# Residual of two attentions added by identity products inside the output projection

## What was changed

The residual of tiles 0 and 1 is put into the projection's PSUM sums by float32 products of the identity with `h`, in place of the four useless products ahead of the last turnings, and that of tiles 2 to 4 between the two halves of the projection; the projection's products add to these sums. The sums of the three pairs of tiles lie in banks 2, 0 and 7 instead of 0, 1 and 2, and useless products of the norms go to bank 1. The additions on VectorE are gone: statistics are taken from PSUM, and ScalarE copies the sums into `h` (`keep_residual`), in the second attention behind its wait for the first factor and ahead of its scaling of tiles 0 and 1. What reads `h` in the norm waits for that copy.

```diff
@@ -286,7 +286,16 @@
             return tensor[:, 2 * k:2 * k + 2, :].rearrange("p t c -> p (t c)")
 
         def bank_sums(k):
+
             return last_out if k == 2 else ps[:, k, 0:2 * EMBED]
+
+        def projected(t):
+
+            return ps[0:rows_of(t), PROJ_BANKS[t // 2], (t % 2) * EMBED:(t % 2 + 1) * EMBED]
+
+        def projected_bank(k):
+
+            return ps[0:rows_of(2 * k), PROJ_BANKS[k], 0:(1 if k == 2 else 2) * EMBED]
 
         def up_bank(unit, part, hf):
 
@@ -626,7 +635,7 @@
             def turn_rows(stage):
 
 
-                stay_busy(BUSY[stage], 3 if stage == 2 else 7)
+                stay_busy(BUSY[stage], (7, 1, 3, 1)[stage])
                 if stage == 0:
                     pe.wait_ge(early_in, 16)
                 for lo, hi, bank in ((0, 3, 3), (3, TILES, 4)):
@@ -643,7 +652,7 @@
                             first.then_inc(turned, 1)
                         rest = pe.transpose(ps[0:REST, bank + 2, at:at + m], n[0:m, t, P:EMBED], ident[0:m, 0:m])
                         if stage == 3 and t in (1, 2):
-                            stay_busy(BUSY_BETWEEN)
+                            stay_busy(BUSY_BETWEEN, 1)
                     rest.then_inc(turned, 1)
 
             def features_ready(stage, hf, k):
@@ -656,15 +665,25 @@
                 if k == 3:
                     pe.wait_ge(x_lo_ready, 4 * stage + 2 + 2 * hf)
 
-            def rows_product(w, chunk_at, ready, signal):
+            def residual_first(layer, tiles, groups_read):
+
+                pe.wait_ge(h_biased, layer + 1)
+                pe.wait_ge(A[layer]["o_ready"], groups_read)
+                for t in tiles:
+                    m = rows_of(t)
+                    mm(projected(t), ident[0:m, 0:m], h[0:m, t, :], t % 2 == 0, False)
+
+            def rows_product(layer, w, chunk_at, ready, signal):
 
                 for t in range(TILES):
+                    if t == 2:
+                        residual_first(layer, range(2, TILES), len(GROUPS) - 1)
                     if t in (0, 2):
                         pe.wait_ge(ready, 2 + t)
                     passes = features(t * P, rows_of(t))
                     for k, (stat, c, part) in enumerate(passes):
                         at = chunk_at[c]
-                        last = mm(token_out(t), stat, w[:, part, at:at + EMBED], k == 0, k == len(passes) - 1)
+                        last = mm(projected(t), stat, w[:, part, at:at + EMBED], False, k == len(passes) - 1)
                     if t % 2 or t == TILES - 1:
                         last.then_inc(signal, 1)
 
@@ -797,12 +816,12 @@
                         turn_outputs(1)
                     if g >= 2:
                         values(g - 2)
-                stay_busy(BUSY_BEFORE_OUTPUTS, 6)
+                residual_first(layer, range(2), len(GROUPS) - 2)
                 turn_outputs(2)
                 turn_outputs(3)
                 if layer == 0:
                     pe.wait_ge(att_lo_ready, 3)
-                rows_product(w, (2 * chunk, 2 * chunk + EMBED), s["ot_lo"], s["proj_done"])
+                rows_product(layer, w, (2 * chunk, 2 * chunk + EMBED), s["ot_lo"], s["proj_done"])
 
             def gates(stage, name, experts):
 
@@ -1117,6 +1136,12 @@
                         at = EARLY_AT["bv"][0] + rest
                         act.activation(dst, src, ACT.Identity, bias=ce[0:m, at:at + 1]).then_inc(s["ot_hi"], 1)
 
+            def keep_residual(layer):
+
+                for k in range(3):
+                    act.wait_ge(stats_ready, TILES * (2 * layer + 1) + min(2 * k + 2, TILES))
+                    copy(bank_of(h, k), projected_bank(k)).then_inc(h_ready, 1)
+
             def keep_rows(layer, experts):
 
                 for hf in range(2):
@@ -1139,6 +1164,7 @@
             act.wait_ge(early_in, 16)
             feature_hi(0)
             attention(0)
+            keep_residual(0)
             feature_hi(1)
             load_table(ACT.Gelu)
             keep_rows(0, EXPERTS0)
@@ -1154,6 +1180,7 @@
             attention(1)
 
             act.wait_ge(factor_ready, 1)
+            keep_residual(1)
             for t in range(2):
                 act.wait_ge(z_ready, t + 1)
                 act.activation(n[:, t, :], n[:, t, :], ACT.Copy, scale=factor[:, t:t + 1]).then_inc(n_scaled, 1)
@@ -1263,8 +1290,13 @@
                 mean, var = moments[:, :, 0], moments[:, :, 1]
 
                 def tile_stats(t):
-                    dve.wait_ge(h_ready, 3 * stage + t // 2 + 1)
-                    dve.bn_stats(stats[:, t, :], h[:, t, :]).then_inc(stats_ready, 1)
+                    if stage % 2:
+                        m = rows_of(t)
+                        dve.wait_ge(A[stage // 2]["proj_done"], t // 2 + 1)
+                        dve.bn_stats(stats[0:m, t, :], projected(t)).then_inc(stats_ready, 1)
+                    else:
+                        dve.wait_ge(h_ready, 3 * stage + t // 2 + 1)
+                        dve.bn_stats(stats[:, t, :], h[:, t, :]).then_inc(stats_ready, 1)
 
                 def tile_moments(t):
                     dve.wait_ge(stats_ready, TILES * stage + t + 1)
@@ -1294,6 +1327,8 @@
                         dve.tensor_scalar(n[:, t, :], n[:, t, :], factor[:, t:t + 1], None, mult).then_inc(n_ready, 1)
                     else:
                         dve.wait_ge(rstd_ready, len(PARTS) * stage + k + 1)
+                        if stage == 1:
+                            dve.wait_ge(h_ready, 3 * stage + k + 1)
                         dve.tensor_scalar(n[:, t, :], h[:, t, :], moments[:, t, 0:1], rstd[:, t:t + 1], sub, mult).then_inc(n_ready, 1)
 
                 add_bank(0)
@@ -1481,14 +1516,8 @@
                         dve.scalar_tensor_tensor(out=dst, in0=src, scalar=ce[0:m, at:at + 1], in1=hi_part, op0=add, op1=sub
                                                  ).then_inc(s["ot_lo"], 1)
 
-            def add_output(layer):
-                def add_bank(k):
-                    if k == 0:
-                        dve.wait_ge(h_biased, layer + 1)
-                    dve.wait_ge(A[layer]["proj_done"], k + 1)
-                    tt(bank_of(h, k), bank_sums(k), bank_of(h, k), add).then_inc(h_ready, 1)
-                return add_bank
-
+            def nothing_to_add(k):
+                pass
 
             dve.memset(h[:, TILES - 1, :], 0.0).then_inc(h_blank, 1)
             for c in range(PATCH_CHUNKS):
@@ -1516,7 +1545,7 @@
             attention(0)
 
 
-            norm(1, add_output(0))
+            norm(1, nothing_to_add)
             feature_lo(1)
 
             def shifted(raw, experts, dst, bias, sem_):
@@ -1645,7 +1674,7 @@
             attention(1)
 
 
-            norm(3, add_output(1))
+            norm(3, nothing_to_add)
             feature_lo(3)
             dve.wait_ge(rstd_ready, len(PARTS) * 4)
             dve.scalar_tensor_tensor(out=shift[:], in0=moments[:, :, 0], scalar=-1.0, in1=rstd[:], op0=mult, op1=mult).then_inc(shift_ready, 1)
@@ -1775,7 +1804,7 @@
 
 BUSY_AT_START = 6
 BUSY = [16, 5, 9, 8]
-BUSY_BEFORE_OUTPUTS = 4
+PROJ_BANKS = [2, 0, 7]
 
 BUSY_BETWEEN = 2
 
```

## What the kernel has to compute

```python
h = concat([cls_tok, patches(x) @ W_proj.T + b_proj])          # 592 x 192
h = h + attention0(layernorm(h))          # ends in  out @ w_proj.T + b_proj
h = h + experts0(layernorm(h))            # best 1 of 4 experts
h = h + local_attention1(layernorm(h))    # ends in  out @ w_proj + b_proj
x = layernorm(h)
h = h + x + experts1(x * rsqrt(mean(x * x) + eps) * scale)     # best 4 of 16 experts
```

## Where the time went without the edit

| | |
|---|---|
| time, median of 3 runs (lowest, highest) | 309.87 us (309.43, 310.24) |
| the profiled execution, its span | 309.24 us, 307.4 us |
| TensorE products busy, share of the span | 295.0 us, 96% |
| VectorE, ScalarE, GpSimd busy | 235.2, 151.4, 120.7 us |
| granted TensorE clock | 1.00 |
| chain that ended last: TensorE, VectorE, ScalarE, GpSimd | 81%, 10%, 3%, 1% |
| VectorE's addition of a bank of sums to h (128x384), of the last tile (80x192) | 0.56 us, 0.32 us |
| statistics of a tile (L1267), mean | 0.34 us |

### Profiler output for the unedited kernel

The page is one execution under the profiler, slowest core; times in us unless marked ns, Lnnn a source line. Parts: engine busy times, 40 slices in busy tenths (PEclk is TensorE's granted clock), DMA queues, the critical chain, the costliest instruction groups (busy, mean ns, idle before and its releaser), DMA issues.

```text
span 307.4 us, 5927 instructions
## 1 busy us (share of the span) xinstructions
PE 295.0 (96%) x2299; PEld 275.7 (90%) x2299; DVE 235.2 (77%) x495; ACT 151.4 (49%) x305; POOL 120.7 (39%) x138
## 2 busy tenths in 40 slices
PE   7989999999999999999989999997999999999995
PEld 7988988886999999998878789887999999999994
DVE  3678966786979698898954568777979798796775
ACT  5628932417333333420891241687655555665561
POOL 5062296633500656102249421300556537451012
PEclk9999999999999999999999999999999999999999
DMA  7999336203006252004042500007797976935002
GB/s 252 418 367 328 99 121 241 93 0 104 0 2 249 111 177 106 2 0 143 2 141 92 192 3 2 1 0 222 227 299 212 277 251 181 318 105 161 0 2 59
DMA packets 12267, 42.76 MB, mean 139 GB/s; under 512 B 1392, under 2 KB 2112, under 8 KB 11600
## 3 DMA queue, kind: packets, MB, share of 16 engines
q1 hardware_dynamic: 8608, 27.37, 26.4%
q0 software_dynamic: 3536, 14.95, 14.6%
q10 hardware_dynamic: 96, 0.06, 0.1%
HBM read 41.89 MB, written 0.49 MB: 138 GB/s over the span
## 4 chain that ended last, share of the span: by engine, by line
PE 81%; DVE 10%; ACT 3%; issue 2%; DMA 1%; POOL 1%; SPq 0%; DVEq 0%; ACTq 0%
PE ps L617 77%; DVE hid_lo L1255 2%; PE ps L750 2%; DMA px_raw<-in_x 1%; PE ps L781 1%; DVE hn L1297 1%; DVE stats L1267 1%; DVE hn L1255 1%; DVE hid L1255 1%; ACT gate_bc L1053 1%; POOL rstd L473 1%; DVE hn L1631 1%; DVE prod L1692 1%; POOL factor L467 1%; ACT lin L1173 1%
## 5 line engine op out<-in xcount | busy, mean ns | idle before, releaser
L496 POOL TENSOR_TENSOR f<-f_raw,f 128x386 fp32r<-128x386 f32 (+2 forms) x76 | 75.1, 1017 | 80.3 <-DMA f<-in_ffn 43.7
L617 PE MATMUL ps<-x_hi,f 128*128 128x296 f32 x288 | 64.3, 304 | 1.0 <-ACT act L1204 1.0
L617 PE MATMUL ps<-x_rest,f 128*128 128x296 f32 x288 | 62.5, 298 | 0.0
L617 PE MATMUL ps<-f,hid_hi 128*128 128x384 f32 (+1 forms) x270 | 55.4, 325 | 0.8 <-DVE hid_lo L1255 0.4
L1255 DVE TENSOR_TENSOR hid_lo<-hid,hid_hi 128x592 fp32r<-128x592 f32 (+1 forms) x49 | 44.1, 903 | 12.6 <-ACT hid_hi L1053 11.8
L617 PEld LDWEIGHTS ps<-x_hi,f 128*128 128x128 f32 x288 | 45.9, 189 | 1.8 <-ACT act L1204 1.3
L617 PEld LDWEIGHTS ps<-x_rest,f 128*128 128x128 f32 x288 | 46.7, 188 | 0.0
L617 PEld LDWEIGHTS ps<-f,hid_hi 128*128 128x128 f32 x270 | 42.4, 181 | 1.3 <-DVE hid_lo L1255 0.7
L1151 ACT ACTIVATE hid<-ps,cl 128x296 f32<-128x296 f32 x48 | 24.3, 508 | 39.2 <-PE ps L617 32.3
L617 PE MATMUL ps<-x_lo,f 128*128 128x296 f32 x144 | 43.0, 299 | 0.0
L1204 ACT ACTIVATE act<-ps,cl 128x296 f32<-128x296 f32 x44 | 22.1, 508 | 35.9 <-PE ps L617 35.6
(11 more groups left out here) (172 smaller groups left out, 525.2 us busy)
## 6 DMA issues: line engine op xcount, KB each, us to landing
f_raw<-in_ffn SPq DMA_DIRECT2D x8, 769.0 KB, 4.2
f<-in_ffn POOLq DMA_DIRECT2D x8, 769.0 KB, 4.8
f_raw<-in_ffn SPq DMA_DIRECT2D x4, 1344.0 KB, 6.1
f<-in_ffn POOLq DMA_DIRECT2D x4, 1344.0 KB, 7.5
gate_bc<-values_by_rows SPq DMA_DIRECT2D x14, 296.0 KB, 5.3
f_raw<-in_ffn SPq DMA_DIRECT2D x8, 288.0 KB, 6.0
f<-in_ffn POOLq DMA_DIRECT2D x8, 288.0 KB, 4.9
gate_bc<-values_by_rows SPq DMA_DIRECT2D x14, 148.0 KB, 6.3
```

What stands on the lines that cost most here:

```text
L496: last = pool.tensor_tensor(lo[:, at:to], raw[:, at:to], hi[:, at:to].bitcast(F32), ALU.subtract)
L617: return pe.matmul(o, lhs, rhs, start=start, stop=stop, skip_group_check=True)
```

## Expected

TensorE was taken to bound the kernel, but to wait at both places of the change. A first turning 2.6 us late, less 0.3, gave 2.3 us and 312.2 us; predicted 312.3 us, range 311.2 to 315.0.

## Measured

The kernel now needs 0.67% more time.

The changed kernel took 311.94 us (median of 6 runs, 311.69 to 312.13) against 309.74 us for the kernel before (median of 6 runs, 309.43 to 310.51): a ratio of 1.0067, 95% interval 1.0053 to 1.0081. It is slower by 2.2 us. The profiled executions took 311.88 and 309.24 us, with spans of 310.0 and 307.4 us.

The account below looks back on a forecast made before the run.

Parts of the forecast that it names:

- Copies behind the factor make the first turning come 2.6 us late: Second attention's norm: ScalarE copies only behind its factor wait, VectorE's centring waits; first turning at about 194.9 instead of 192.33.
- single steps: Second attention, factor to first turning: copy 0.49, centring 0.74, moments/spread 0.3, centring 0.4, statistics 0.34, copy 0.35, scaling 0.4, signals 0.25.
- the 0.25 us for signals: Second attention's norm: last term of the path from the factor to the first turning, behind the scaling of tile 0.
- The turnings start 0.4 us earlier: Before the last turnings: two of four useless products go; second half's turnings start about 0.4 us earlier, including 0.23 us idle.
- the second half starts 0.4 us later for the three identity products: Between the projection's halves: three added products, about 0.33 us each, start the second half some 0.4 us later.
- The spread comes 0.1 to 0.2 us earlier in either attention: Norm's first two tiles: spread waits behind statistics of tiles 2 and 3, so comes about 0.1 to 0.2 us earlier.
- TensorE's idle time may bring its clock down: Second attention's norm: TensorE idles some 2 us; if its granted clock, 1.0, fell, 1 to 4 us more.
- If the copies were hidden: Strongest opposing case: copies hidden behind VectorE's other work, the two stages keep only their gains, 309.4 us.
- the 0.3 us for both attentions: Gain subtracted in the forecast's sum: 2.6 less 0.3 is 2.3 us.

## Afterwards

### Why the prediction was right, point by point

The main cause of the measured 2.2 us is the place of ScalarE's copies in its program in the second attention. They stand behind its wait for GpSimd's first factor and in one block ahead of the scaling of tiles 0 and 1. With two of them put ahead of that wait and the third behind the scaling, and nothing else touched, the kernel took 309.72 us against 309.47 for the one before: 0.25 us more, in place of 2.20.

- *Copies behind the factor make the first turning come 2.6 us late; slower by 2.3 us in all, 312.3 us.* Right in mechanism, and near in size. From the factor's end to the first turning it took 3.15 us instead of 0.54, which is 2.61 more; the forecast added up 3.27 us of single steps, which is 2.73 more. All but the 0.25 us for signals had the lengths of rows of the kernel before. The 2.6 us of the forecast were already counted with a factor 0.14 us earlier (191.65 instead of 191.79 us); counted in that way, from VectorE's last outputs to the first turning, 2.28 us were measured (9.62 instead of 7.34). The wait runs through four engines: ScalarE for GpSimd, VectorE for ScalarE's copy, ScalarE again for the statistics of the last tile, TensorE for ScalarE. With all three copies ahead of the factor, which removes only the first of these waits, 0.85 us of loss was left; with the third copy behind the scaling as well, 0.25 us. The Trainium skill, in PSUM — Partial Sum Buffer, section Engine vs sequencer instructions, calls the queues of ScalarE, VectorE and GpSimd strict FIFO; by that rule a copy whose data is ready can't pass a wait ahead of it, and the trace agrees: ScalarE stood idle up to 191.84 us with the first bank ready since 188.9 us.
- *The turnings start 0.4 us earlier with two useless products fewer, the second half starts 0.4 us later for the three identity products.* Measured from VectorE's last outputs, 0.37 us earlier and 0.38 us later. The three took 0.93 us (forecast 0.33 each), of which some 0.2 us was a wait that the projection had anyway. Without them, with the residual of tiles 2 to 4 left out, the loss against the kernel before fell from 2.20 to 0.83 us, 1.37 us for both attentions, and the traces give 0.68 us in the first and 0.74 in the second.
- *The spread comes 0.1 to 0.2 us earlier in either attention, and in the first that is all.* In the second it came 0.16 us earlier (5.53 instead of 5.69 us behind the start of VectorE's last outputs), as forecast; the first attention gained 0.22 us in the trace, a little more. What VectorE saves by not adding 0.56 us a bank, TensorE mostly spends on identity products, since the statistics wait for tiles 2 and 3 (VectorE now idles 1.25 us ahead of them). The factor ended 0.33 us earlier in the second attention (6.47 instead of 6.80 us): the other 0.17 us is that GpSimd took 0.71 us for it instead of 0.88, which the forecast did not have. The first row is of the kernel before, the second of the changed one.

```profile
190.68 0.15 DVE L1277 TENSOR_SCALAR spread<-moments 128x2 f32<-128x2 f32 x1
...
190.86 0.15 DVE L1309 TENSOR_SCALAR spread<-moments 128x2 f32<-128x2 f32 x1
```

- *TensorE's idle time may bring its clock down, for 1 to 4 us more.* It didn't. TensorE's loads stood idle for 1.88 us ahead of the first turning, and the granted clock stayed at 1.00, the level of 2.4 GHz. The columns below are us, busy time (instructions) of each engine, granted clock, share of the DMA engines and GB/s, for the stretch with the wait in the changed kernel. The Trainium skill, in TensorE: Matmul & The Clock Gate, section What's actually happening, says that the array's clock depends on how busy it has been recently. Here the granted clock kept its upper level through this wait; in another norm and other kernels it fell, as the last section shows.

```profile
192.00:194.00 2.00, 1.37 (x9) 1.07 (x7) 1.54 (x8) 0.71 (x2) 0.38 (x1) 1.00 0.00 0
194.00:196.00 2.00, 1.04 (x7) 0.87 (x8) 1.85 (x9) 1.02 (x3) 1.50 (x3) 1.00 0.00 0
```

- *If the copies were hidden, the time would be 309.4 us.* This side of the forecast was wrong: it expected about 0.5 us less than the 309.87 us of the kernel before. With two copies ahead of the factor and the third behind the scaling it was 309.72 us, 0.25 us more than before, as two terms were missing. The forecast counted the useless products behind the projection as free. They begin when the second half ends, so a later second half pushes them into the first turning: it started at 192.78 us, 0.6 us after the scaled tile was there. With six instead of eight it started right behind the scaling in the trace, and the kernel took 309.31 us against 309.39 for the one before, which is no difference clear of the scatter. And VectorE stops for 0.25 us in the norm of an untouched stage, which took back the first attention's gain: with the change in the first attention alone the kernel took 309.46 us against 309.47.

The time of the change itself came out at 311.94 us, 2.20 over before, in the range of 311.2 to 315.0. That the forecast of 2.3 us came so near is in part luck. Its sum took off the second attention's gain twice, once in the factor's time and once in the 0.3 us for both attentions; its own terms give 2.73 less 0.14 less some 0.15, which is about 2.4 us. The traces give 2.61 for the late copies, less 0.33 and 0.22 for the two gains and 0.03 us behind the first turning, and 0.26 us for VectorE's stop, 2.29 us in all: larger gains and a stop that was not foreseen cancelled each other.

### What to carry to other kernels

When work moves from one engine to another (here additions from VectorE to TensorE, with a copy on ScalarE), look for the program position of the new instruction on its engine: what stands ahead of it that it doesn't need, and what stands behind it that others need. Three copies of 0.33 to 0.49 us each cost nearly 2 us (2.20 us of loss against 0.25) by standing between a wait and the work that others needed first. Filler products have a price as soon as what comes before them ends later; count them again after each change around them.

### What the runs showed of the hardware

- VectorE stopped for 0.25 us ahead of the last tile of the norm between the first mixture of experts and the second attention, in all six traces of changed kernels and not in that of before, though the text of that stage is the same in all. Each chain, that of before too, has another such stop of 0.24 us some two microseconds earlier (at 141.43 us in that of before). The profile names no engine for them ("issue"). Among what these kernels share is fewer instructions on VectorE ahead of that place. Beside the later stop GpSimd is at its power for the same norm: in the changed kernel it had begun at 143.51 us and VectorE's instruction at 143.83, in the kernel before VectorE's came first (143.45, GpSimd 143.46); but no GpSimd work runs beside the stop at 141.43. No run varied either, and the cause stays open.
- GpSimd's first factor of the second attention (128x2) took 0.71 us in the two traces in which VectorE idled beside it (the change, and the change without the products between the halves), and 0.88 to 0.89 us in the five in which VectorE's centring ran beside it. Which property of the work beside it costs the 0.17 us was not tried.
- Statistics of a tile took 0.354 us from PSUM and 0.344 us from SBUF in median: reading the sums where they lie costs 0.01 us a tile, against 0.56 us for adding a bank of two tiles first.
- A float32 product of 128x128 with 128x192 by the identity took 0.31 us (three in 0.93), while five float32r products of that size for one tile took 0.55 us: the residual added in float32 costs more than half of the tile's projection.
- TensorE's granted clock fell in a place that the change does not touch, and only in some traces: in that of the first attention alone (and in that without the products between) it went to 0.50, the level of 1.2 GHz, for about three microseconds behind the norm between the first mixture and the second attention, where TensorE had been waiting for single tiles. The rows are stretches of the trace of the first attention alone, with the columns of those above.

```profile
144.00:145.00 1.00, 0.57 (x5) 0.26 (x4) 1.00 (x5) 0.00 (x0) 0.85 (x1) 1.00 0.93 382
146.00:147.00 1.00, 0.51 (x4) 0.17 (x2) 0.86 (x3) 0.72 (x3) 0.07 (x1) 1.00 0.00 0
148.00:149.00 1.00, 1.00 (x6) 1.00 (x6) 0.97 (x2) 0.63 (x1) 0.00 (x0) 0.50 0.00 0
...
151.00:152.00 1.00, 1.00 (x9) 1.00 (x9) 0.29 (x1) 0.98 (x2) 0.00 (x0) 1.00 0.00 0
```

  It cost little: from the first product behind that norm to VectorE's last outputs of the second attention it took 38.05 us there (147.05 to 185.10), 37.90 in the kernel before (147.09 to 184.99) and 37.93 in the changed one (147.40 to 185.33), whose traces kept 1.00 at that place.
